# A first stage reordered and the halo work moved, in a block-sparse attention and mixture-of-experts layer on 8 cores

### What does this kernel compute?

```python
def _mra2_full(Q, K, V):                       # B*16 heads, 2048 tokens, head size 16
    Qb, Kb, Vb = (in blocks of 32 tokens)      # n = 64 blocks
    Qh, Kh, Vh = (Qb.mean(2), Kb.mean(2), Vb.mean(2))
    low = einsum('bnd,bmd->bnm', Qh, Kh) * SCALE
    row_max = low.max(-1, keepdims=True)
    norm = low - row_max + 5000.0 * band       # band: |i - j| <= 1
    top_vals, idx = top_k(norm.reshape(Bm, n * n), 256)
    hi_mask = norm >= top_vals[:, -1]
    # exact softmax numerators in the 256 chosen block pairs, block means elsewhere,
    # joined with the correction of the two maxima
...
x = layernorm(x + attention(x, Wq, bq, Wk, bk, Wv, bv))
x = layernorm(x + ffn(x))    # 15 experts, top 2, and a shared part whose gate is a causal convolution of 3 taps
```

### What does the change do?

The last quarter of x is loaded and summed in two halves; only 2 instead of 4 projection matmuls are issued ahead of the means, and block values and own maxima are issued before the search. Three scalar terms of the threshold are worked out in rounds 2 to 4 of the mantissa search, which leaves three steps after the last count in place of seven. Masks are -1 and 0 and are scaled when copied out of PSUM, so one pass over `norm` goes. In `attend` the halo's mask, maximum, exponential and transposes move from heads 4 and 5 to steps 0 to 16 behind `ALL`, its value products from step 2 to step 20 behind it. The small loads of the halo's rows are spread over heads 2 to 7, and x for the residual is loaded in heads 8 to 15 instead of 4 to 11.

```diff
-        EARLY, AFTER_MEANS, BEFORE_SEARCH = 4, 6, 8
+        EARLY, AFTER_MEANS, BEFORE_SEARCH = 2, 6, 8
...
-                for k in range(KCH):
+                for k in range(KCH - 1):
                     sp.dma_start(xt[:, k], t["xt"][k]).then_inc(xt_in[k], 16)
+                for a in range(HALVES):
+                    sp.dma_start(xt[:, KCH - 1, a], t["xt"][KCH - 1][:, a]).then_inc(xt_in[KCH - 1 + a], 16)
...
+                for a in range(HALVES):
+                    dve.wait_ge(xt_in[KCH - 1 + a], 16)
+                    nc.vector.reduce_sum(xsum[:, a, (KCH - 1) * KT:], xt[:, KCH - 1, a].rearrange("p (n t) -> p n t", t=BLK),
+                                         AX_X).then_inc(blocks_summed, 1)
...
+                    if j == 2:
+
+                        step(nc.vector.tensor_scalar(ULP, U, 2.0 ** -MANTISSA, None, ALU.mult))
+                        step(nc.vector.tensor_scalar(NEXT, ULP, K0, None, ALU.mult))
+                    if j == 3:
+                        step(nc.vector.tensor_scalar(MORE, K0, -1.0, POS, ALU.add, ALU.mult))
+                        step(nc.vector.tensor_scalar(MORE, MORE, 1.0, None, ALU.add))
+                    if j == 4:
+                        step(nc.vector.tensor_scalar(STEP, ULP, MORE, None, ALU.mult))
...
-                step(nc.vector.tensor_scalar(ULP, U, 2.0 ** -MANTISSA, None, ALU.mult))
-                step(nc.vector.tensor_scalar(C, total(), ENOUGH, POS, ALU.is_ge, ALU.subtract))
-                step(nc.vector.scalar_tensor_tensor(T, C, ULP, V, ALU.mult, ALU.add))
-                step(nc.vector.scalar_tensor_tensor(V, K0, T, POS, ALU.mult, ALU.mult))
-                step(nc.vector.scalar_tensor_tensor(T, ULP, K0, T, ALU.mult, ALU.subtract))
-                step(nc.vector.tensor_scalar(F, POS, -1.0, None, ALU.add))
-                step(nc.vector.scalar_tensor_tensor(TH, T, F, V, ALU.mult, ALU.add))
+                step(nc.vector.tensor_scalar(LAST, V, MORE, NEXT, ALU.mult, ALU.subtract))
+                step(nc.vector.tensor_scalar(C, total(), ENOUGH, STEP, ALU.is_ge, ALU.mult))
+                step(nc.vector.tensor_tensor(TH, C, LAST, ALU.add))
...
-                nc.vector.tensor_tensor_scan(tie_rank[:], work[:], work[:], 0.0, ALU.add, ALU.max)
-                step(nc.vector.tensor_scalar(norm[:], norm[:], TH, -MASK_Q, ALU.is_le, ALU.mult))
+                step(nc.vector.tensor_tensor_scan(tie_rank[:], work[:], work[:], 0.0, ALU.add, ALU.max))
...
-                step(nc.vector.scalar_tensor_tensor(work[:], tie_rank[:], NEED, work[:], ALU.is_le, ALU.mult))
-                nc.vector.scalar_tensor_tensor(maskb[:], work[:], MASK_Q, norm[:], ALU.mult, ALU.add).then_inc(masks_ready, 1)
+                step(nc.vector.scalar_tensor_tensor(work[:], tie_rank[:], NEED, work[:], ALU.is_gt, ALU.mult))
+                nc.vector.scalar_tensor_tensor(maskb[:], ge[:], -1.0, work[:], ALU.add, ALU.subtract).then_inc(masks_ready, 1)
...
-                nc.vector.tensor_copy(mt[:].rearrange("p n b -> p (n b)"), mask_at_ps).then_inc(mt_done, 1)
+                nc.vector.tensor_scalar(mt[:].rearrange("p n b -> p (n b)"), mask_at_ps, MASK_Q, None, ALU.mult).then_inc(mt_done, 1)
...
+                pe.wait_ge(means_copied, 1)
+                block_values()
                 pe.wait_ge(qbd_ready, 1)
...
                 for m in range(AFTER_MEANS, BEFORE_SEARCH):
                     product(m)
...
+                own_maxima()
                 same, before = adders[:, 0], adders[:, 1]
...
-                PRODUCTS_AT, HALO_AT = 2, 2 + NU * HALVES - BEFORE_SEARCH
+                HALO_AT = NU * HALVES - BEFORE_SEARCH
...
-                    if n == 0:
-                        own_maxima()
-                    elif n == 1:
-                        block_values()
-                    elif n < HALO_AT:
-                        product(BEFORE_SEARCH + n - PRODUCTS_AT)
+                    if n < HALO_AT:
+                        product(BEFORE_SEARCH + n)
...
-        HALO_MASK, HALO_MAX, GATHER_AT, SPREAD_AT = (4 * TILES + r for r in (1, 7, 12, 18))
-        HALO_EXP_AT, TURN_AT = (5 * TILES + r for r in (10, 28))
-        HALO_V, HALO_COPY, HALO_FOLD, HALO_HEADS, HALO_TOKEN, HALO_VAR = (ALL + r for r in (2, 6, 8, 9, 12, 13))
+        HALO_MAX, GATHER_AT, SPREAD_AT, HALO_EXP_AT, TURN_AT = (ALL + r for r in (0, 6, 10, 12, 16))
+        HALO_V, HALO_COPY, HALO_FOLD, HALO_HEADS, HALO_TOKEN, HALO_VAR = (ALL + r for r in (20, 22, 24, 25, 28, 29))
...
-                    if h == 0:
-                        halo_mask_rows(0)
-                        halo_mask_rows(1)
-                    if h == 1:
-                        halo_mask_rows(2)
+                    if 2 <= h < 2 + KCH:
+                        halo_mask_rows(h - 2)
+                    if h == 2 + KCH:
                         halo_low_rows()
-                    if h == 2:
-                        halo_mask_rows(3)
+                    if h == 3 + KCH:
                         halo_maxima_and_x()
...
-                    if 4 <= h < 4 + OWN_T // P:
+                    if h >= HEADS - OWN_T // P:
...
-                    if step == HALO_MASK:
+                    if step == HALO_MAX:
                         halo_mask()
-                    if step == HALO_MAX:
                         halo_max()
```

More of the change, by code:

```diff
@@ L131, in prepare @@
         w_in, wv_in, small_in, search_in = sem("w_in"), sem("wv_in"), sem("small_in"), sem("search_in")
-        xt_in = [sem(f"xt_in{k}") for k in range(KCH)]
+        xt_in = [sem(f"xt_in{k}") for k in range(KCH + 1)]
         xq_in = [sem(f"xq_in{k}") for k in range(QCH)]
@@ L353, in step @@
                     dve.wait_ge(sel, steps[0])
-                T, U, SG, POS, V, C, K0, TH, NEED, F, VM, ULP = (st[:, i:i + 1] for i in range(12))
+                T, U, SG, POS, V, C, K0, TH, NEED, F, VM, ULP, NEXT, MORE, STEP, LAST = (st[:, i:i + 1] for i in range(16))
                 CNT, NGE, NEQ = (cnt[:, i:i + 1] for i in range(3))
@@ L451, in product @@
                         pe.wait_ge((xt_in if which == "k" else xq_in)[cc], 16)
+                        if which == "k" and cc == KCH - 1:
+                            pe.wait_ge(xt_in[KCH], 16)
                         if n >= 4:
@@ L458, in product @@
                         mm.then_inc(qk_ready, 1)
[L460 to L482, removed]
                 def block_values():
@@ L501, in own_maxima @@
                     last.then_inc(rmx_ready, 1)
+                pe.wait_ge(w_in, 16 * 3)
+                for m in range(EARLY):
+                    product(m)
+                pe.wait_ge(blocks_summed, KCH + 1)
+                for w, weights in enumerate((wq, wk)):
+                    for oh in range(HALVES):
+                        g = w * HALVES + oh
+                        for a in range(HALVES):
+                            last = nc.tensor.matmul(ps_m[:, 0, g * NBLK:(g + 1) * NBLK], weights[:, a, oh * P:(oh + 1) * P], xsum[:, a],
+                                                    start=(a == 0), stop=(a == HALVES - 1))
+                last.then_inc(means_ready, 1)
+                for m in range(EARLY, AFTER_MEANS):
+                    product(m)
+                pe.wait_ge(means_copied, 1)
+                block_values()
+                pe.wait_ge(qbd_ready, 1)
+                for q in range(NBLK // SEG):
+                    for oh in range(HALVES):
+                        last = nc.tensor.matmul(ps_m[oh * NBLK:(oh + 1) * NBLK, 1, q * NBLK:(q + 1) * NBLK],
+                                                qbd[:, oh, q].rearrange("p h s -> p (h s)"), means[:, 1, oh], start=True, stop=True)
+                last.then_inc(lows_ready, 1)
+                for m in range(AFTER_MEANS, BEFORE_SEARCH):
+                    product(m)
+                own_maxima()
                 same, before = adders[:, 0], adders[:, 1]
@@ L701, in attend @@
                 S1["pair", step // 2] = len(S1)
-            if step == ALL:
+            if step == HALO_V:
                 S1["halo"] = len(S1)
@@ L794, in _ @@
                         sp.dma_start(gu_w[:, h - 1, 1], t["up"][:, h - 1]).then_inc(w_in, 16)
-                    if 4 <= h < 4 + OWN_T // P:
-                        c, j = divmod(h - 4, CHUNK // P)
-                        sp.dma_start(xin[:, c, j], t["x"][ds((h - 4) * P, P)]).then_inc(x_in, 16)
+                    if h >= HEADS - OWN_T // P:
+                        c, j = divmod(h + OWN_T // P - HEADS, CHUNK // P)
+                        sp.dma_start(xin[:, c, j], t["x"][ds((h + OWN_T // P - HEADS) * P, P)]).then_inc(x_in, 16)
             @block.gpsimd
@@ L937, in halo_mask @@
                     step_(nc.vector.scalar_tensor_tensor(hs[:].rearrange("p (b t) -> p b t", t=BLK),
-                                                         hmask[:].unsqueeze(2).to_broadcast([P, CHUNK // BLK, BLK]), MASK_K,
```

(1 more changed line is left out.)

### What does the profiler show before the change?

How to read it: one execution, slowest core, us unless ns; L and a number is a source line. 1 busy time by engine, 2 the same in 40 slices (tenths; PEclk the granted TensorE clock), 3 DMA queues, 4 the chain that set the end, 5 groups by cost and what they waited for, 6 DMA issues and landing times. The chain is left out here.

```text
span 617.2 us, 12219 instructions; the slowest of 8 cores (611.9 to 617.2 us)
## 1 busy us (share of the span) xinstructions
PE 550.6 (89%) x4579; PEld 217.1 (35%) x4579; DVE 493.1 (80%) x835; ACT 400.7 (65%) x779; POOL 164.9 (27%) x224
## 2 busy tenths in 40 slices
PE   1877777899989999999999999999947999899993
PEld 0422441122323233233232323223224566466552
DVE  2488878999989999999999999993047787886555
ACT  1433110189878989899999899897956788242222
POOL 8233007201220222012201221011023677422221
PEclk9989886589989999999999999999979899999998
DMA  8421931036456347745685557740050000001000
GB/s 212 118 101 69 133 64 33 9 59 94 81 80 109 66 73 122 112 81 99 101 124 84 98 87 113 98 80 27 1 173 1 1 2 1 0 2 35 1 0 34
DMA packets 33136, 42.87 MB, mean 69 GB/s; under 512 B 8051, under 2 KB 23669, under 8 KB 32950
## 3 DMA queue, kind: packets, MB, share of 16 engines
q1 hardware_dynamic: 32438, 41.46, 36.8%
q10 hardware_dynamic: 640, 0.64, 0.5%
HBM read 33.02 MB, written 6.56 MB: 64 GB/s over the span
## 5 line engine op out<-in xcount | busy, mean ns | idle before, releaser
L909 DVE TENSOR_REDUCE mx<-s 128x1 f32<-128x1024 f32 x256 | 299.0, 1218 | 8.7 <-PE s L1033 6.4
L887 ACT ACTIVATE pt<-s 128x512 f32<-128x512 f32 x512 | 272.6, 600 | 38.2 <-PE s L1049 35.8
L1033 PE MATMUL s<-ka,qa 64*128 64x512 f16 x512 | 168.6, 405 | 8.5 <-DVE mx L909 5.4
L1075 PE MATMUL acc<-pt,v 128*32 128x256 f32 x2048 | 164.9, 394 | 0.9
L1049 PE MATMUL s<-qa,ka 64*128 64x512 f16 x512 | 161.5, 387 | 1.0 <-issue 0.3
L1075 PEld LDWEIGHTS acc<-pt,v 128*32 128x32 f32 x2048 | 41.0, 108 | 99.4 <-ACT pt L887 58.2
L1049 PEld LDWEIGHTS s<-qa,ka 64*128 64x128 f16 x512 | 36.6, 93 | 106.8 <-ACT pt L887 81.3
L816 POOL TENSOR_TENSOR mb<-mfull,down 128x8 f16<-128x8 f32 x16 | 3.2, 202 | 228.3 <-DVE mfull L913 228.3
L1368 ACT ACTIVATE sg<-gu 128x512 f32<-128x512 f32 x32 | 19.1, 597 | 61.1 <-PE gu L1651 58.9
L1305 POOL TENSOR_TENSOR h_lo<-hh,h_hi 128x512 f16<-128x512 f32 x32 | 37.1, 1161 | 71.3 <-ACT h_hi L1356 71.3
L1524 DVE TENSOR_TENSOR hh<-sg,gu 128x512 f32<-128x512 f32 x32 | 22.0, 686 | 38.2 <-issue 32.6
(11 more groups left out here) (268 smaller groups left out, 608.5 us busy)
## 6 DMA issues: line engine op xcount, KB each, us to landing
qa<-s_q SPq DMA_DIRECT2D x96, 128.0 KB, 4.3
ka<-s_k SPq DMA_DIRECT2D x96, 64.0 KB, 4.7
qa<-em SPq DMA_DIRECT2D x134, 16.0 KB, 1.8
gu_w<-in_xt SPq DMA_DIRECT2D x4, 512.0 KB, 9.6
s_k<-parts SPq DMA_DIRECT2D x8, 256.0 KB, 2.2
s_wide<-em SPq DMA_DIRECT2D x15, 128.0 KB, 5.0
qa<-s_wide SPq DMA_DIRECT2D x30, 64.0 KB, 4.4
gu_w<-in_gate SPq DMA_DIRECT2D x15, 128.0 KB, 4.1
```

What stands on the lines that cost most here:

```text
L887: nc.scalar.activation(pt[:, tile % PTS], s2[:, entry % RINGS], ACT.Exp, scale=1.0 / SCORE_UNIT).then_inc(s2_free, 1)
L909: nc.vector.reduce_max(mx[:, h % TINY, tq, half:half + 1], s1[:, entry % 2].rearrange("p a k -> p (a k)"), AX_X).then_inc(s1_free, 1)
L1033: mm = nc.tensor.matmul(s1[:, entry % 2, w % 2], qa[0:ROWS, h % 2, kc, tq * P:(tq + 1) * P], ka[0:ROWS, h % 2, kc * CHUNK:(kc + 1) * CHUNK ...
L1075: last = nc.tensor.matmul(acc[i * VW:(i + 1) * VW, h % 2], v[:, h, k], probs, start=(k == 0), stop=(k == KT - 1))
```

### How long did it take before?

| | before |
|---|---|
| median of 3 runs | 617.69 us (616.85 to 637.15) |
| profiled execution: time, span of the slowest core | 619.02 us, 617.2 us |
| PE, DVE, ACT, POOL busy, share of the span | 89%, 80%, 65%, 27% |
| DVE busy, 250 to 376 us | 122.84 of 126 us |
| DVE and PE busy, 422 to 450 us | 3.27 and 27.72 of 28 us |
| mean granted TensorE clock of core 4, 0 to 88 us | 0.95 |

### What was predicted before the run?

It took VectorE to bound the heads in attend, and TensorE's order the path before the search. Sum: 617.5 - 3.3 (first stage) - 6 (halo heads) + 2 (tail) = 610.2 us, 80% range 605 to 615.

### Did it help?

Change in run time: -0.55%.

The changed kernel takes 0.9945 of the time before, 95% interval 0.9918 to 0.9972: 3.4 us faster, with 1.7 to 5.1 us inside the interval. 7.3 us had been forecast.

The account below looks back on a forecast made before the run.

Parts of the forecast that it names:

- the first stage: Everything before the first row maximum: earlier means, added scalar steps and a shorter end of the search, together 3.3 us less.
- the heads with the halo: In attend, 176 to 225 us: only 34 row maxima fit there; moving the halo out makes it 6 us less.
- the tail behind the last row maximum: VectorE free, TensorE full: transposes, gather and spread about 1.5 us, ScalarE's halo exponential perhaps 0.5; 2 us back.
- behind the last count: End of the search: four steps go (1.0 us), the pass over norm (0.5 us), fillers end before the masks (1.8 us).
- The added scalar steps: In the search, whose rounds otherwise keep their length: they cost about 0.5 us.
- the low scores: Before the search: means start about 2.5 us sooner, but projections and block values stand between, so only 0.5 us gained.
- The rival way: Tail: TensorE waits for each halo hop, low scores begin later at low clock; costs 10 us, 620 us; no own chance.

### Why was the prediction right in direction and wrong in size?

The forecast was 7.3 us (617.5 to 610.2 us, range 605 to 615), the result 3.4 us (0.9945, interval 0.9918 to 0.9972). The direction held, and 617.5 less 3.4 us lies just inside the range, but the gain is less than half of the forecast. The forecast summed three terms: the first stage 3.3 us less, the heads with the halo 6 us less, the tail behind the last row maximum 2 us more.

1. **The term that failed: what the halo's leaving is worth in the phase of row maxima (from the first to the last one), 6 us forecast, 2.5 us measured (321.1 to 318.6 us, medians of eight cores).** Heads 4 and 5, which held the halo's softmax, gave back 5.5 us. What was missing is that the same 16 heads took 3.2 us elsewhere: 2.5 us in the row maxima of heads 7, 10 and 13 and 0.7 us in head 1. The forecast treated every other head as unchanged because its own work is unchanged. That 6 us came near the 5.5 us is in part luck. The rows were read from core 4, where the halo cost 7.1 us; its mask took 1.58 us there and 0.69 us on six of the eight cores. And 1.27 us as the pace of a row maximum elsewhere stands in no row: undisturbed heads took 19.79 us for 16, which is 1.24 us each.

2. **The cause of the 2.5 us is where TensorE's instruction packets fall.** In every head GpSimd subtracts a shift, SyncE stores the result into `qa` by eight small DMAs, and TensorE's first score of the head needs the first two of them. In the changed kernel a 16,384-byte packet of the instruction queue q8 starts 0.1 to 1.7 us behind the first of these stores in heads 6, 9 and 12; their first score comes 1.2, 1.3 and 0.7 us late (medians), time in which TensorE stands still. Before, only heads 6 and 12 lost 0.6 and 0.2 us. The row maxima of the next head bear the delay, hence heads 7, 10 and 13. In eight traces together 146 of 147 head starts with such a packet 0.1 to 1.85 us behind the store were late by over 0.3 us, and 697 of 701 without one were on time. It was shown by moving the packets, with arithmetic and loads as they are. 120 empty instructions on TensorE ahead of the heads moved the late heads to 4, 7 and 12, with 1.3 us lost in all in place of 3.3 us, and shortened the phase from 318.6 to 316.6 us, 0.4 us of it in head 1. 256, as many as one packet holds, put the late heads back to 6, 9 and 12. The first of these kernels took 0.9905 (0.9873 to 0.9938) of the time before, the second 0.9969 (0.9950 to 0.9987), two intervals that do not overlap, while the first overlaps that of the changed kernel, 0.9945 (0.9918 to 0.9972). Only about 0.8 us of the gain in time of 120 instructions can be credited to the heads, though, as a packet now fell ahead of the first score tile, and the first row maximum came 1.1 us later behind the masks. With all loads as before the change the late heads stayed at 6, 9 and 12. The halo work alone, on the first stage of before, has them too (1.9 us faster in all, the three late heads 3.5 us). The loss is thus an effect of the change, not of its idea: it took some instructions out of heads 4 and 5, and every border behind them shifted against the heads. How the packet delays the stores inside a DMA engine is inferred from their overlap; no trace names the engine on which they met.
   The Trainium skill, page "Runtime: NRT & Kernel Launch", section "Instruction fetch mechanics", says that each sequencer fills its instruction memory over a DMA queue of its own in 16 KiB blocks of 256 instructions, and calls a crossing "mostly hidden". The traces agree on the block (16,384-byte packets, and the pattern came back after 256 instructions). They agree on the hiding where a block missed the stores: of 325 head starts with a packet of q8 between 2 us before and 3 us behind the first store, but outside the stretch above, one was late by over 0.3 us. Where a block met a store on the critical path it cost 0.3 to 1.8 us. By the Trainium skill, page "DMA: Bandwidth & Descriptors", section "Queues, rings and completion order", a DMA engine alternates between its queues packet by packet, which would let a small store wait for a large packet; no run here shows the alternation itself.

3. **The first stage: 3.3 us forecast, 2.8 us measured at the first row maximum, and 2.0 us in time with this part alone (0.9967, interval 0.9948 to 0.9987).** At its end 3.3 us had been forecast behind the last count, and 3.0 us came: the fillers are done before the masks, and the masks begin to be transposed 6.5 us behind the start of the last count instead of 9.5 us. The added scalar steps cost 0.2 us (search 53.8 to 53.9 us, medians of each core's own length; 0.5 us expected), and from the transposition to the first row maximum it is 0.3 us more. At its beginning the means start 2.2 us sooner (15.7 for 18.0 us), but the low scores only 0.3 us (22.5 for 22.8 us), since four products and the block values now stand between; 0.5 us had been forecast. What the forecast left to its rival is TensorE's clock, which reaches 2.4 GHz later on some cores. On core 7 of the changed kernel it does so at 21.7 us, and the low scores began at 24.9 us, 2.4 us behind the median; that core was the slowest, 612.8 us against a median of 608.9 us. It is no single case: with the new first stage 13 of 48 cores reached 2.4 GHz at 20.1 us or later, with the old one none of 16 (18.0 us at the latest), and these cores were the slowest in five of six traces. As the time is that of the slowest core, this fits a gain in time below that of the median core (2.0 for 2.8 us); how much of the difference it makes is not shown, and 2.8 us lies inside the interval as well. The traced execution of before, too, had a slowest core 3.7 us behind its median; that was core 4, where the clock fell once more in head 4. Which edit delays the clock was not tested. (The mean granted clock of 0.95 in the table of before leaves out the first 18 us of core 4, for which the trace records none.)

4. **The tail: 2 us more forecast, 1.5 us measured** (34.3 to 35.8 us). The transposes and the exponential cost what their rows say, in groups of core 4 behind 408 us:

```profile
L1120 PE MATMUL s<-identity,hs 128*128 128x128 f32 x8 | 1.2, 288 | 0.0
...
L884 ACT ACTIVATE hs<-hs,neg 128x512 f32<-128x512 f32 x1 | 0.7, 707 | 0.0
...
L944 DVE SCALAR_TENSOR_TENSOR hs<-hmask,hs 128x512 f32<-128x512 f16 x1 | 0.7, 680 | 0.0
```

5. **The rival way (TensorE waits in the tail for each hop of the halo's chain, and low scores begin late at the low clock; 620 us)** was wrong in its first half and right in kind in its second. Of the halo's hops, 6 to 16 steps behind the last maximum, only one held up a weight load of TensorE, for 0.41 us on core 4 in front of the spread; the matmuls there waited once, for 0.2 us. The low clock did hit single cores, one of them by some 2 us, but not by 10.

6. Head 1 took 0.7 us more in the traced run (21.0 for 20.3 us), and that is TensorE's clock. Around the first heads the granted clock is at 1.2 GHz for 31 to 38 us, and of head 1 itself 14.1 us lay there in the changed kernel, 12.4 us before (medians). On 64 cores of eight traces head 1 took 0.44 us more for each microsecond at that level, which makes 0.7 us here. With the loads put back it was 12.0 us and head 1 took 20.08 us, with the first stage alone 11.9 us and 20.06 us, so the change does not bring it about by itself; what sets the end of this stretch was not tested.

### What carries over to other kernels?

When work leaves a stretch that an engine bounds, its own cost comes back there (here 5.5 us, where 6 us were forecast); read that cost from the median of the cores, as the slowest one may carry an accident of its own, and check afterwards whether heads or tiles that nobody touched have kept their length, one by one, since a sum hides a gain and a loss. A wait that the profile gives to "issue", in a loop whose other rounds don't have it, may be a small DMA on the critical path that met an instruction packet; padding by a known number of empty instructions shows it cheaply, and a pad of a whole packet is the control. Look then at the whole kernel: the pad of 120 gave 1.9 us back in one stretch and took 1.1 us in another. The better repair is to have slack in front of the stores that a first tile waits for, as every further edit moves the borders again.

### What did the runs show of the hardware that was not expected?

- The place of a border between instruction packets is worth time: kernels that differ only in 120 empty instructions of 0.05 us each, put into idle gaps, differ by 1.9 us in the phase of row maxima (318.6 and 316.6 us), and with 256 the heads that lost time are late again (317.8 us; the 0.7 us to the changed kernel lie in head 1). The same program with one change ahead of the loop may be faster or slower for this alone.
- The same VectorE instruction, the negation of 128 maxima in one partition, took 214 to 216 ns in head 4 on all eight cores (before) and 1106 to 1111 ns behind the last maximum (after). The mask of the halo's scores took 1541 and 1584 ns in head 4 on two cores and 691 to 693 ns on the other six, and 680 to 683 ns behind the last maximum on all. What else used the memory at these moments was not looked into.
- Cores with the same program left TensorE's lower clock between 15.7 and 21.7 us after the start, and the core that left it last was the slowest of the chip. Over the six traces with this first stage it was 14.7 to 25.3 us.
- How much of a head lies at 1.2 GHz is worth time even where VectorE bounds the heads at 2.4 GHz: 0.44 us for each microsecond in head 1, on 64 cores within 0.03 us.
